# Another fixed sequence of slot and stage turns in a fused attention and feed-forward kernel

## The chip, the cores and the metric

The kernel runs on one core of one Trainium2 chip. The metric is device time in microseconds (us) of one execution; the time before is the median of three runs. A core has five engines that run their own instruction streams in order and meet through semaphores: TensorE (PE in the profile, with its weight loads as PEld), VectorE (DVE), ScalarE (ACT), GpSimd (POOL) and SyncE (SP), which here issues the loads and stores of the steady part. Any wait in a stream holds everything behind it in that stream.

## What is computed

The input x is 128 sequences of 32 tokens with 512 features: 4096 tokens, in 32 tiles of 128 tokens. Cut to what matters:

```python
x = x + attn(cond(x))              # cond: x @ w_eff.T, weights quantised to a codebook plus a low-rank part
x = x + ffn(cond2(x))              # cond2: base product plus experts of rank 16, gated by the top 2 of 8

# attn: layer norm; rounding to 8 bits; q, k, v with weights rounded to -1, 0, 1; rope;
#       32 heads over 8 key groups, softmax over the 32 tokens of a sequence; rounding; output product
# ffn:  RMS norm; rounding to 8 bits; gate and up (1376 wide) with 8-bit weights; silu(gate) * up;
#       rounding; down product
```

All weights are prepared once, ahead of the tiles (about the first 116 us).

## The kernel before

A tile of 128 tokens goes through 32 stages, from `cond` to `out` (the tuple `STAGES`). Four tiles are in flight, one in each of four slots; a slot has its own buffers and two PSUM banks. Eight tiles pass through each slot one after another. Within a stage each engine has its own piece of code, in the functions `stage(s, k, it)` that every engine's block defines: for instance `router` is eight matmuls on PE, then steps L780 to L790 on DVE and an exponential on ACT; `gates` is L793 to L805 on DVE alone; `hg_T` is a transpose on PE that needs L805; `rms` is L813 to L824 on DVE; `hidden0` to `hidden2` are L833 and L837 on DVE and a multiply (L387) on POOL; `gate_up0` to `gate_up2` are two matmul groups on PE, emptied by L828 and L830 on DVE; `down` is eleven matmuls, then L852 on DVE; `out` is an add (L390) on POOL and the store from SP; `cond` is the load of `xT` from SP and eight matmuls (L924) on PE.

What sets the order is a string of 128 digits, `TURNS`: each digit is a slot, and means that this slot does its next stage. `ENTER` says at which stage each slot stands at turn 0. From the two, `ORDER` is built as a list of (slot, stage, ahead), where `ahead` is 1 once the slot has gone past `out` and is on its next tile. All five engines issue their pieces of the stages in this one order (`rounds`), so the order in an engine's stream is the order of the turns in which that engine has a piece. A pass through the 128 turns is one stage of each kind for each slot. The first two passes are written out (in the first only the turns with `ahead` 1 exist), six are a loop on each engine (`Fori`), and the last has only the turns with `ahead` 0.

SP issues, in the order of the turns, `out`'s store after POOL's add, and `cond`'s two loads; a load that stands behind a store waits until that store's data are ready.

Of the kernel before, what the change touches and what calls it, by code (L numbers as in the profile page):

```python
# [5 lines left out]
def adaln_attn_ffn_kernel(nc, d):  # L6
# [37 lines left out]
    with ctx:  # L44
# [123 lines left out]
        def phase(name, *ns):  # L168
            group, out, before = sems(name), [], 0
            for n in ns:  # L170
# [33 lines left out]

        TURNS = ("2112301231202031203103021301131223120210320130323012031201323120"
                 "2132231002332132302123211023031023110301230311203210300130302010")
        ENTER = (15, 9, 1, 7)
        ORDER, nxt = [], list(ENTER)  # L210
        for turn_of in map(int, TURNS):
            ORDER.append((turn_of, STAGES[nxt[turn_of] % len(STAGES)], nxt[turn_of] // len(STAGES)))
# [897 lines left out]
```

## Time and profile before

| | |
|---|---|
| time, median of three runs | 1128.04 us (1126.25 to 1131.81) |
| span of the profiled execution | 1129.8 us |
| TensorE busy | 949.8 us, 84% |
| VectorE busy | 898.6 us, 80% |
| ScalarE busy | 530.0 us, 47% |
| GpSimd busy | 396.9 us, 35% |
| instructions | 16847 |

The rows are of one profiled execution. Busy times are unions of an engine's instructions; a matmul's end is modelled. "Idle before" names what ended an engine's idle time, as inferred from semaphores; "issue" means that nothing in the profile accounts for it. In rows by stretch stand start, end and length, then busy time and instructions of PE, PEld, DVE, ACT and POOL, the mean granted clock of TensorE, the DMA engines' share and GB/s. The granted clock is the share of full speed that TensorE was given. The prologue lasts until 116.3 us; the passes of the loop take between 123.2 and 128.0 us each.

### The profile page before, as it was taken

The page shows a single profiled execution, that of the slowest core. Times are in us where ns is not written, and L with a number is a line of the kernel's source. Part 1 is how long each engine was busy: PE and PEld are TensorE (multiplying, and loading weights), DVE is VectorE, ACT ScalarE, POOL GpSimd, SP SyncE. Part 2 cuts the span into 40 slices and gives each one's busy share as a digit, 9 for nine tenths or more (in the row PEclk, how much of TensorE's full clock was granted, in tenths as well). Part 3 has the DMA queues.
Part 4 walks back from the last instruction along what each step waited for, and adds up shares of the span by engine and source line. Part 5 has one row for each costly group of instructions (what it writes and reads, how often), then busy time and mean ns, then how long its engine had stood idle before and what let it go on. Part 6 is the DMA issues. An engine that isn't in the chain of part 4 may idle for free.

```text
span 1129.8 us, 16847 instructions
## 1 busy us (share of the span) xinstructions
PE 949.8 (84%) x5741; PEld 550.0 (49%) x5741; DVE 898.6 (80%) x2267; ACT 530.0 (47%) x1001; POOL 396.9 (35%) x354
## 2 busy tenths in 40 slices
PE   4125798989898989989898989889898989898995
PEld 1023365545554555445554555445554555445642
DVE  4975687888787877887788877887888878888784
ACT  2065155444454445444454445445554445444543
POOL 2033232245223532345234532344324432354233
PEclk9655999999999999999999999999999999999999
DMA  8044000020000100020000200010001100020000
GB/s 301 19 147 172 0 1 2 1 84 28 1 1 29 67 19 0 0 84 28 0 0 29 83 1 0 28 56 29 0 0 65 47 1 0 28 71 13 1 10 28
DMA packets 20363, 41.72 MB, mean 37 GB/s; under 512 B 2720, under 2 KB 3264, under 8 KB 19792
## 3 DMA queue, kind: packets, MB, share of 16 engines
q1 hardware_dynamic: 19968, 40.21, 10.3%
q0 software_dynamic: 336, 0.88, 0.3%
q8 instruction: 18, 0.29, 0.1%
q14 instruction: 41, 0.34, 0.1%
HBM read 32.69 MB, written 8.39 MB: 36 GB/s over the span
## 4 chain that ended last, share of the span: by engine, by line
PE 38%; DVE 37%; issue 9%; ACT 6%; DMA 5%; POOL 4%; SPq 1%; DVEq 0%; POOLq 0%; ACTq 0%
PE bank L1011 6%; PE bank L924 6%; PE bank L915 5%; DMA xT<-in_x_T 3%; PE bank L1000 3%; PE bank L949 3%; PE bank L994 2%; PE bank L983 2%; PE bank L1028 2%; DVE small L796 2%; DVE area L830 2%; DVE area L833 2%; DVE small L837 2%; PE bank L970 2%; PE bank L957 2%
## 5 line engine op out<-in xcount | busy, mean ns | idle before, releaser
L387 POOL TENSOR_TENSOR area<-area 128x512 f32<-128x512 f32 (+1 forms) x96 | 114.4, 1192 | 251.4 <-DVE area L833 251.4
L924 PE MATMUL bank<-w_eff,xT 128*128 128x512 f32 x256 | 119.1, 610 | 14.3 <-DMA xT<-in_x_T 13.4
L994 PE MATMUL bank<-w_c,area 128*128 128x512 f32 x256 | 115.1, 592 | 0.0
L526 ACT ACTIVATE area<-area,small 128x512 f32<-128x512 f32 (+1 forms) x96 | 64.6, 673 | 87.2 <-DVE area L828 87.2
L1011 PE MATMUL bank<-w_gate,work_bf 128*128 128x512 bf16 (+1 forms) x384 | 90.0, 357 | 13.7 <-DVE area L828 13.1
L364 POOL TENSOR_TENSOR area<-area 128x640 f32<-128x640 f32 x32 | 49.4, 1545 | 137.0 <-DVE area L741 137.0
L1011 PE MATMUL bank<-w_up,work_bf 128*128 128x512 bf16 (+1 forms) x384 | 90.0, 357 | 0.0
L915 PE MATMUL bank<-consts,area 128*128 128x128 f32 x512 | 74.9, 280 | 12.4 <-ACT area L485 11.8
L1028 PE MATMUL bank<-w_down,area 128*128 128x512 bf16 (+1 forms) x352 | 82.2, 382 | 0.0
L924 PEld LDWEIGHTS bank<-w_eff,xT 128*128 128x128 f32 x256 | 47.2, 194 | 70.2 <-issue 48.1
L915 PEld LDWEIGHTS bank<-consts,area 128*128 128x128 f32 x512 | 59.7, 144 | 24.7 <-ACT area L485 21.9
L828 DVE TENSOR_TENSOR area<-bank,gate_s 128x512 f32<-128x512 f32 (+1 forms) x96 | 60.3, 628 | 13.3 <-PE bank L1011 11.8
L380 POOL TENSOR_TENSOR x<-x,xt 128x512 f32<-128x512 f32 x32 | 40.7, 1271 | 84.0 <-issue 84.0
L994 PEld LDWEIGHTS bank<-w_c,area 128*128 128x128 f32 x256 | 46.3, 190 | 45.9 <-issue 45.9
L367 POOL TENSOR_TENSOR area<-area,consts 128x1024 f32<-128x1024 f32 x32 | 61.1, 1909 | 20.6 <-ACT area L475 20.6
L915 PEld LDWEIGHTS bank<-consts,work 128*128 128x128 f32 x384 | 45.4, 141 | 47.1 <-issue 25.8
L833 DVE SCALAR_TENSOR_TENSOR area<-area 128x512 f32<-128x512 f32 (+1 forms) x96 | 66.0, 688 | 0.0
L1020 PE MATMUL bank<-consts,area 128*128 128x128 f32 (+1 forms) x352 | 51.9, 282 | 16.3 <-ACT area L536 11.1
L915 PE MATMUL bank<-consts,work 128*128 128x128 f32 x384 | 59.5, 277 | 6.2 <-ACT work L466 5.2
L830 DVE TENSOR_TENSOR area<-bank,up_s 128x512 f32<-128x512 f32 (+1 forms) x96 | 60.4, 629 | 4.6 <-PE bank L1011 4.1
L949 PE MATMUL bank<-area 128*32 128x256 f32 x1024 | 61.9, 382 | 1.2 <-POOL area L367 1.2
L1011 PEld LDWEIGHTS bank<-w_gate,work_bf 128*128 128x128 bf16 x384 | 36.6, 100 | 53.7 <-issue 34.0
(194 smaller groups left out, 2080.0 us busy)
## 6 DMA issues: line engine op xcount, KB each, us to landing
xT<-in_x_T SPq DMA_DIRECT2D x32, 256.0 KB, 2.7
xt<-in_x_tok SPq DMA_DIRECT2D x32, 256.0 KB, 3.0
out<-work SPq DMA_DIRECT2D x32, 256.0 KB, 2.0
area<-in_ffn_wd SPq DMA_DIRECT2D x4, 688.0 KB, 6.7
area<-in_ffn_wg SPq DMA_DIRECT2D x10, 256.0 KB, 2.7
area<-in_ffn_wu SPq DMA_DIRECT2D x10, 256.0 KB, 2.9
area<-in_w_qkv SPq DMA_DIRECT2D x1, 1536.0 KB, 15.5
consts<-in_consts SPq DMA_DIRECT2D x1, 1034.0 KB, 5.5
```

Source lines behind the costliest of these rows:

```text
L367: nc.gpsimd.tensor_tensor(k_bd[s].rearrange("p (b g q) -> p b g q", b=NB, g=G), k_T[s].rearrange("p (b q) -> p b q", b=NB).unsqueeze(2).to ...
L387: nc.gpsimd.tensor_tensor(hid_u[s][:, lo:hi], hid_u[s][:, lo:hi], hid_t[s][:, lo:hi], ALU.mult).then_inc(hid_ok.sem[s], 1)
L526: A(hid_t[s][:, lo:hi], hid_g[s][:, lo:hi], ACT.Tanh, scale=deq[s][:, 1:2]).then_inc(gu_tanh.sem[s], 1)
L828: V.tensor_tensor(hid_g[s][:, lo:hi], B[0][:, 0:hi - lo], gate_s[:, lo:hi], ALU.mult).then_inc(gu_sc.sem[s], 1)
L830: V.tensor_tensor(hid_u[s][:, lo:hi], B[1][:, 0:hi - lo], up_s[:, lo:hi], ALU.mult).then_inc(gu_sc.sem[s], 1)
L833: V.scalar_tensor_tensor(hid_t[s][:, lo:hi], hid_t[s][:, lo:hi], 1.0, hid_g[s][:, lo:hi], ALU.add, ALU.mult).then_inc(gu_h.sem[s], gu_h.fu ...
L915: last = TR(dst[:, i * P:(i + 1) * P], src[:, i * P:(i + 1) * P], idn)
L924: last = MM(B[0][:, :], xT[s][:, c, :], w_eff[:, c, :], start=c == 0, stop=c == KC - 1)
L949: last = MM(dst[b * SEQ:(b + 1) * SEQ, :], q_T[s][:, q0:q0 + SEQ], k_bd[s][:, b * 256:(b + 1) * 256], start=True, stop=True, tile_position ...
L994: MM(B[0][:, :], x1T[s][:, c, :], w_c2[:, c, 0:D], start=c == 0, stop=False)
L1011: last = MM(B[j][:, 0:hi - lo], work_bf[s][:, c, :], wt[:, c, lo:hi], start=c == 0, stop=c == KC - 1)
L1028: last = MM(B[1][:, :], hid_bf[s][0:n, f, :], w_down[0:n, f, :], start=f == 0, stop=f == FC - 1)
```

## The change

The diff replaces the two constants. No instruction is added or removed.

```diff
-        TURNS = ("2112301231202031203103021301131223120210320130323012031201323120"
-                 "2132231002332132302123211023031023110301230311203210300130302010")
-        ENTER = (15, 9, 1, 7)
+        TURNS = ("2302013322101202303102311030312310231010302013031012012203123302"
+                 "3120012310321031013102210231020102323301032120312221312302132133")
+        ENTER = (30, 29, 22, 26)
```

With `ENTER` of (30, 29, 22, 26) slot 2 stands at `gate_up0` at turn 0, which before was the case at turn 76. In both orders the slots come to `cond` in the order 0, 1, 3, 2. The first pass now has 107 turns and the last 21, where before they had 32 and 96.

Three places show how the streams move. Buffers carry the slot's number: `work1` and `xT1` are of slot 1, and slot s has the banks 2s and 2s + 1. On PE, from the last part of slot 2's `qkv` to slot 0's `hg_T` (L997), before:

```order
L935 MATMUL bank5<-w_qkv,work_bf2 128x256 x4
L991 MATMUL bank1<-w_c2,area 128x136 x4
L994 MATMUL bank0<-w_c2,area 128x512 x4
L915 MATMUL bank2<-consts,work1 128x128 x4
L940 MATMUL bank5<-consts,area 128x128
L915 MATMUL bank4<-consts,area 128x128 x4
L997 MATMUL bank1<-consts,area 128x128
```

and now:

```order
L935 MATMUL bank5<-w_qkv,work_bf2 128x256 x4
L915 MATMUL bank6<-consts,area 128x128 x4
L915 MATMUL bank7<-consts,area 128x128 x4
L915 MATMUL bank3<-consts,area 128x128 x4
L991 MATMUL bank1<-w_c2,area 128x136 x4
L994 MATMUL bank0<-w_c2,area 128x512 x4
L915 MATMUL bank2<-consts,work1 128x128 x4
L940 MATMUL bank5<-consts,area 128x128
L915 MATMUL bank4<-consts,area 128x128 x4
L970 MATMUL bank6<-area 64x128 x8
L983 MATMUL bank3<-w_o,work_bf1 128x512 x4
L997 MATMUL bank1<-consts,area 128x128
```

`p_T` of slot 3 and `att` of slot 1 have moved ahead of slot 0's `router` (L991, L994), and `pv` of slot 3 (L970) and `o` of slot 1 (L983) between it and `hg_T`.

On PE, from `down` of slot 1 (L1028 into bank 3) to the next `cond` of slot 1 (L924 from `xT1`), before:

```order
L1028 MATMUL bank3<-w_down,area 128x512 x11
L1020 MATMUL bank6<-consts,area 128x128 x4
L1020 MATMUL bank7<-consts,area 128x128 x4
L1020 MATMUL bank6<-consts,area 128x128 x2
L1020 MATMUL bank6<-consts,area 96x128
L1028 MATMUL bank7<-w_down,area 128x512 x11
L924 MATMUL bank2<-w_eff,xT1 128x512 x4
```

and now:

```order
L1028 MATMUL bank3<-w_down,area 128x512 x11
L924 MATMUL bank0<-w_eff,xT0 128x512 x4
L1020 MATMUL bank6<-consts,area 128x128 x4
L1020 MATMUL bank7<-consts,area 128x128 x4
L1020 MATMUL bank6<-consts,area 128x128 x2
L1020 MATMUL bank6<-consts,area 96x128
L1028 MATMUL bank7<-w_down,area 128x512 x11
L924 MATMUL bank2<-w_eff,xT1 128x512 x4
```

`cond` of slot 0 has moved between the two. In the same way `down` of slot 0 now stands between `gate_up0` and `gate_up1` of slot 2, which before followed each other.

On DVE, from the router's L790 of slot 2 to its L805, before:

```order
L790 TENSOR_SCALAR small2<-consts,topi2 128x8
L833 SCALAR_TENSOR_TENSOR area<-area 128x512
L793 SCALAR_TENSOR_TENSOR small2<-consts,topi2,small2 128x8
L796 TENSOR_TENSOR small2<-small2 128x8
L798 TENSOR_REDUCE small2<-small2 128x1
L800 RECIPROCAL small2<-small2 128x1
L803 TENSOR_SCALAR small2<-small2 128x8
L805 TENSOR_TENSOR area<-bank5,small2 128x128
```

and now:

```order
L790 TENSOR_SCALAR small2<-consts,topi2 128x8
L793 SCALAR_TENSOR_TENSOR small2<-consts,topi2,small2 128x8
L796 TENSOR_TENSOR small2<-small2 128x8
L798 TENSOR_REDUCE small2<-small2 128x1
L800 RECIPROCAL small2<-small2 128x1
L803 TENSOR_SCALAR small2<-small2 128x8
L805 TENSOR_TENSOR area<-bank5,small2 128x128
L833 SCALAR_TENSOR_TENSOR area<-area 128x512
```

`hidden0` of slot 1 (L833) has moved behind L805. The order of SP's loads and stores is the same in both.

## Rows read from the trace of the kernel before

**Rows 1.** The page: busy time, and POOL's add of stage o.

```profile
PE 949.8 (84%) x5741; PEld 550.0 (49%) x5741; DVE 898.6 (80%) x2267; ACT 530.0 (47%) x1001; POOL 396.9 (35%) x354
...
L380 POOL TENSOR_TENSOR x<-x,xt 128x512 f32<-128x512 f32 x32 | 40.7, 1271 | 84.0 <-issue 84.0
```

**Rows 2.** Busy time by stretch: two passes of the loop, and the tail.

```profile
533.20:657.80 124.60, 113.05 (x696) 66.14 (x697) 101.81 (x268) 60.83 (x116) 46.46 (x41) 0.99 0.08 26
...
782.80:906.10 123.30, 111.60 (x696) 65.09 (x696) 101.99 (x269) 60.72 (x116) 46.40 (x41) 1.00 0.08 26
...
1097.20:1129.80 32.60, 18.82 (x92) 9.32 (x89) 18.18 (x43) 11.83 (x19) 12.71 (x11) 0.95 0.09 33
```

**Rows 3.** What PE waited for, five passes (408.4 to 1029.2): total, times, longest.

```profile
PE bank L997 <- DVE area L805: 18.0, 15, 2.7
PE bank L924 <- DMA xT<-in_x_T: 8.9, 10, 1.3
PE bank L915 <- ACT area L485: 7.7, 10, 1.3
PE bank L1011 <- DVE area L828: 6.8, 5, 1.4
```

**Rows 4.** Groups on PE, the same five passes (20 tiles): busy, mean ns | idle.

```profile
L1028 PE MATMUL bank<-w_down,area 128*128 128x512 bf16 (+1 forms) x220 | 50.9, 380 | 0.0
...
L983 PE MATMUL bank<-w_o,work_bf 128*128 128x512 bf16 x80 | 22.3, 405 | 0.0
...
L970 PE MATMUL bank<-area 128*64 128x128 f32 x320 | 22.2, 281 | 0.0
```

**Rows 5.** Timeline, slot 0's router and gates (545 to 551): start, length, instruction, idle.

```profile
545.10 1.54 POOL L364 TENSOR_TENSOR area<-area 128x640 f32<-128x640 f32 x1 [9.57 <-DVE area L741]
545.67 1.00 DVE L790 TENSOR_SCALAR small<-consts,topi 128x8 f32<-128x8 f32 x1
546.64 1.04 POOL L373 TENSOR_TENSOR area<-area,consts 128x512 f32<-128x512 f32 x1
547.85 1.91 POOL L367 TENSOR_TENSOR area<-area,consts 128x1024 f32<-128x1024 f32 x1 [0.17 <-ACT area L475]
548.34 1.45 DVE L803 TENSOR_SCALAR small<-small 128x8 f32<-128x8 f32 x1
```

**Rows 6.** Timeline, DVE from slot 0's h_round to slot 2's gates (586 to 596).

```profile
586.42 0.51 DVE L837 TENSOR_REDUCE small<-area 128x1 f32<-128x352 f32 x1
...
588.90 0.68 DVE L813 TENSOR_REDUCE small<-work 128x1 f32<-128x512 f32 x1
...
591.42 0.69 DVE L833 SCALAR_TENSOR_TENSOR area<-area 128x512 f32<-128x512 f32 x1
...
592.28 1.21 DVE L796 TENSOR_TENSOR small<-small 128x8 f32<-128x8 f32 x1
...
593.91 0.23 DVE L803 TENSOR_SCALAR small<-small 128x8 f32<-128x8 f32 x1
594.25 0.29 DVE L805 TENSOR_TENSOR area<-bank,small 128x128 f32<-128x128 f32 x1
```

**Rows 7.** Chain that ended last, around slot 1's cond: start, length, what.

```profile
619.02 1.28 POOL work L390
...
621.01 2.69 DMA xT<-in_x_T
...
623.74 3.71 PE bank L924 x8
```

**Rows 8.** Timeline, PE at slot 2's gate_up1 (600 to 609).

```profile
606.51 1.02 PE L1011 MATMUL bank<-w_gate,work_bf 128*128 128x512 bf16 x4 [1.37 <-DVE area L828]
```

**Rows 9.** Timeline, DVE's first step after a back edge, and after the loop.

```profile
532.39 0.70 DVE L710 BATCH_NORM_STATS2 small<-bank 128x6 f32<-128x512 f32 x1 [2.26 <-issue]
...
1026.17 0.69 DVE L710 BATCH_NORM_STATS2 small<-bank 128x6 f32<-128x512 f32 x1
```

**Rows 10.** Busy time by stretch after slot 0's hg_T wait; columns as in [rows 2].

```profile
550.00:552.80 2.80, 2.56 (x11) 2.22 (x12) 1.66 (x3) 1.22 (x3) 0.00 (x0) 0.50 0.00 0
```

## The prediction

> **What bounds the kernel now.** I read the page's shares first, then busy time by pass, then what TensorE (PE below) waited for, then the timeline at those waits. PE is busy for 84% of the span and VectorE (DVE) for 80% [rows 1]. Inside the steady passes it is tighter: in the pass from 533.2 to 657.8 us PE works 113.05 of 124.6 us, DVE 101.81 [rows 2]. The work that PE must do takes nine tenths of a pass; an order of turns can at most give back the rest, about 11 us a pass.
>
> Where those 11 us go is a short list. Over five passes PE waited 18.0 us for DVE L805 ahead of the transpose of stage hg_T, 8.9 us for DMA xT ahead of cond, 7.7 us for ScalarE (ACT) L485 ahead of p_T and 6.8 us for DVE L828 ahead of gate_up1 [rows 3]: 3.6, 1.8, 1.5 and 1.4 us per pass. The remaining 3 us are gaps inside h_T, which no order of turns moves, and waits under 0.8 us. A second reading of [rows 2]: 696 matmuls take 113.05 us in one pass at a mean clock of 0.99, and 111.60 us in another at 1.00, so a pass with a fall of the clock pays 1.45 us.
>
> I call the slots a, b, c, d in the order in which they enter cond (slots 0, 1, 3, 2).
>
> **What the change is.** Each engine issues the same instructions for each turn; only the turns stand in another order, and the cyclic order is cut elsewhere: turn 0 now lies where turn 76 lay. Up to small shifts the cycles are alike, so I cost the places where a wait stands now, or where a producer and its consumer come closer.
>
> *Slot a's hg_T, 2.7 us now.* In [rows 5] DVE runs the small router steps L790 and L803 for 1.00 and 1.45 us. In slot d the same L803 takes 0.23 us [rows 6]. During the long ones POOL is busy: L364 from 545.10, L373 from 546.64, L367 from 547.85, and each long step ends about when the POOL instruction beside it does. L790, L793 (as long as L790) and L803 together lose 0.77 + 0.77 + 1.22 = 2.76 us, the whole PE wait. In the new order PE does p_T of c and att of b ahead of router, and pv of c and o of b between router and hg_T: pv and o are 22.2/20 + 22.3/20 = 2.2 us [rows 4]. On DVE, att of b comes in ahead of router (about 2 us), but POOL's L364 and L373 then run before router, not beside it. Only L367 can still meet L803, worth 1.22 us. Bounds: 0 to 2.7 us of wait; I take 0.8, near the one-meeting price. Gain 1.9 per pass.
>
> The Trainium skill (SBUF — State Buffer, section "SBUF: two separate sides") says that VectorE and GpSimd share one port pair as an exclusive lock, so the later one is held for the other's whole instruction. The long steps of [rows 5] agree; by that rule the wait would come out near 1.2 or at 0, as L803 meets L367 or not.
>
> *Slots b, c, d at hg_T, 0.9 us together now (3.6 less 2.7).* In b, rms (a reduce of 0.68 us [rows 6] and five steps of 0.15 to 0.21) now stands between router and gates on DVE, and only o (1.1 us) comes in on PE: 0 becomes 0.7 us, bounds 0 to 1.8. In d, z_T and h_T stood between router and hg_T, and now nothing does: some 2.1 us of cover go. On DVE hidden0 of b (L833, 0.69 us) leaves the place between router and gates, and with it POOL's multiply beside which L796 took 1.21 us instead of 0.17 [rows 6]. The stretch from h_round's first step at 586.42 to L805's end at 594.54 shrinks by 0.69 + 1.04 from 8.1 to 6.4 us. I take 1.0 us of wait for d and 0.15 for c: together 1.85, so +0.95.
>
> *gate_up1 of slot d, 1.4 us now.* Nothing stands between gate_up0 and gate_up1 of d, and PE waits 1.37 us until L828 has emptied the bank [rows 8]. Now down of a (50.9/20 = 2.5 us of matmuls [rows 4]) lies between: wait 0, gain 1.4. What is late next is DVE itself, about 2 us behind PE there; the first rival takes that up.
>
> *The x loads ahead of cond, 1.8 us now.* The chain is down, DVE's L852, POOL's add L390 at 619.02, the store's issue on SP, the load of xT behind it in SP's queue (2.69 us), cond at 623.74 [rows 7]. SP's order is unchanged, but PE's is not: cond of a (3.71 us [rows 7]) now stands between b's down and b's cond, where it stood ahead of both, so the wait there, up to 1.3 us [rows 3], is covered. For a, h_T and down of b replace gate_up0 of d and z_T, some 2 us more than now. c's distance stays, and as nothing delays PE ahead of it any more I give it 0.4 of wait. Gain 1.8 - 0.4 = 1.4.
>
> *p_T of slot b, 1.3 us now.* softmax and p_T of b had one o (1.1 us) between them, while ACT did the exponentials, o's eviction and L485 in a row. Now att, cond and att_T lie between. a's p_T grows by 0.25. Gain 1.05.
>
> *New closeness.* x1_T of d follows o of d after one gate_up1 (about 1.75 us), and POOL's add alone takes 1.27 us [rows 1], behind ACT's eviction and, in POOL's queue, hidden2 of a and the power step of c: 0.4 to 1.3 us, I take 0.85. Seven more places come within some tenths: gate_up1 and gate_up2 of a (0.15, 0.25), gate_up2 of c (0.5), att_T of b (0.3), z_T of d (0.3), scores of a (0.2), softmax of b against c (0.1): 1.8. For what I do not see I add 0.6, since each wait that goes lets another come out; 0 to 2.5.
>
> Sum per pass: -1.9 + 0.95 - 1.4 - 1.4 - 1.05 + 0.85 + 1.8 + 0.6 = -1.55 us; each slot has eight tiles, so eight passes: -12.4 us.
>
> **The clock.** Five times in the trace PE's clock falls within 2 us of the end of slot a's wait; [rows 10] shows one, granted 0.50. With the wait under 1 us I expect four of the five falls to go: 4 x 1.45 = -5.8. Bounds 0 and -9.
>
> **The ends.** The fill enters the slots at nearly the same distances as now, so I price it at nothing; three slots that overlap hide each other's latencies, and one bubble more would cost about 2 us. The tail: from gate_up0 of the last d to the end 32.6 us pass, with 18.82 of PE busy [rows 2], so it is a chain of latencies. Now h_round of c and b's down lie ahead of d's last steps, and one more down must fit in: -1.5, bounds -4 and +3.
>
> **Sum against the profiled execution:** 1129.8 - 12.4 - 5.8 - 1.5 = 1110. The median of the runs shown, 1128.04, lies 1.8 below the span, so the forecast is **1109 us**, 1.7% faster.
>
> **The rivals.**
>
> *The cut moves a stall (about 1117).* At the loop's back edge DVE stands still for 2.26 us ahead of L710; on the way out of the loop the same L710 follows with no gap [rows 9]. Now norm of d has slack and hides it. After the change the edge lies ahead of d's gate_up0 evictions, where DVE is behind PE, so about 1.7 us would reach PE in each of five passes: +8.5. Against it: DVE's loop now starts at another address, and its gap may depend on that. The Trainium skill (Runtime: NRT & Kernel Launch, section "Instruction fetch mechanics") says that a taken branch to code outside the fetched window waits until that is fetched by DMA; the gap agrees, and by that rule it stays or goes with where the loop's code falls in blocks.
>
> *It is only a rotation (about 1126, no change).* The cycles are so alike that each wait may merely move to the next consumer, as DVE has only some 20 us free in a pass [rows 2]. Then the ends alone change, by 2 us. Against: two of the waits, xT and gate_up1, get PE work put right behind their producer.
>
> *POOL meets the router in two slots (about 1146, slower).* If POOL's instructions fall beside L790, L793 and L803 in a as now, and in b as well, a's gain of 1.9 goes and b's wait rises from 0.7 to 2.7: 3.9 a pass, 31 us, and the falls of the clock stay, 6 more. From 2.4 us a pass on ((1129 - 1110)/8) such stretching eats the gain. For: which POOL instruction meets which step hangs on tenths. Against: in b POOL has nothing due between lora's power step and o's add.
>
> **How the numbers follow.** Forecast 0.43, edge stall 0.21, rotation 0.19, POOL in two slots 0.17. Half a per cent, 5.6 us, is about what a measurement here can tell from no change. Faster holds the forecast and nearly all of the edge case: 0.63. Same: the rotation and a little of the edge case, 0.20. Slower: 0.17. The forecast's own bounds (hg_T of a 0 or 2.7, the unseen 0 or 2.5, the clock, the tail) reach from 1097 to 1121, the edge case to 1124, the rotation with its half per cent to 1133. The range 1097 to 1134 leaves out most of the slower rival and a little below.
>
> **What would show it.** Right: PE's wait for L805 falls to about 2.6 us a pass, its wait for DMA xT to under 0.5, for L828 ahead of d's gate_up1 to near 0; L803 near 0.23 us in most slots; the clock 1.00 in most passes; a pass about 121.5 us. The edge case: DVE idle at the back edge ahead of its first eviction, and PE waiting over 1 us for L828. Wrong: L790, L793 or L796 at 1 us in several slots, or a new PE wait over 2 us, above all at x1_T of d or hg_T of d.

## The result, and the profile after

The changed kernel takes **1064.86 us** (median of 4 runs, 1063.32 to 1066.53) against 1128.87 of the kernel before in the same comparison: a ratio of 0.944, 95% interval 0.941 to 0.947, so 5.6% faster. The forecast was 1109 us with a range of 1097 to 1134: the direction came, the gain was three times as large, and the time lies outside the range. The profiled execution spans 1061.5 us, 68.3 less than before.

The page of the changed kernel, busy time and one of the DMA queues [rows 1]:

```profile
PE 925.0 (87%) x5661; PEld 547.9 (52%) x5741; DVE 851.3 (80%) x2267; ACT 528.4 (50%) x1001; POOL 398.1 (38%) x354
...
q14 instruction: 16, 0.13, 0.0%
```

The trace lacks 80 of PE's 5741 matmul records, so PE's busy time is shown some us too low. DVE does the same 2267 instructions in 47 us less; 32 of these are the three small steps shown further down. Queue 14 carries instructions, that is, code that an engine fetches: 16 packets, where the kernel before has this row on its page:

```profile
q14 instruction: 41, 0.34, 0.1%
```

Two passes of the changed kernel by stretch; columns and counterpart in [rows 2]:

```profile
565.91:681.55 115.64, 109.70 (x688) 65.39 (x696) 96.42 (x269) 60.59 (x116) 46.57 (x40) 1.00 0.08 27
912.82:1028.29 115.47, 109.70 (x688) 65.45 (x696) 96.43 (x269) 60.59 (x116) 46.52 (x40) 1.00 0.08 27
```

A pass takes 115.6 us at full clock; before, 123.3 at full clock and 124.6 with a fall. That is the whole gain: 7.6 us in each of eight passes are 61 us, and six falls of the clock that are gone, at 1.45 us each, are 8.7. The two make 1.4 us more than the spans differ by; the tail has grown by as much. DVE's busy time in a pass fell from 101.81 us to 96.42.

What PE waited for in five passes (450.24 to 1028.3), to set beside [rows 3]; the view has two more rows, of 0.8 us each and put down to no engine:

```profile
PE bank L1020 <- ACT area L536: 13.0, 20, 1.3
PE bank L915 <- POOL x L380: 5.6, 5, 1.1
PE bank L933 <- ACT work_bf L469: 3.4, 5, 0.7
PE bank L957 <- DVE area L752: 1.8, 5, 0.4
...
PE bank L924 <- DMA xT<-in_x_T: 0.7, 3, 0.3
```

L805, L485 and L828, 32.5 us together before, have left the list, and xT has gone from 8.9 to 0.7. New are POOL's L380 (x1_T of slot 2, 1.1 a pass) and a rise of L536 (inside h_T), of which the same view of before had 6.8 us.

DVE's small router steps over the whole run, first before, then after (busy, mean ns):

```profile
L796 DVE TENSOR_TENSOR small<-small 128x8 f32<-128x8 f32 x32 | 21.9, 684 | 3.4 <-ACT small L510 2.5
...
L803 DVE TENSOR_SCALAR small<-small 128x8 f32<-128x8 f32 x32 | 17.1, 535 | 1.1
...
L790 DVE TENSOR_SCALAR small<-consts,topi 128x8 f32<-128x8 f32 x32 | 13.6, 424 | 1.1
```

```profile
L790 DVE TENSOR_SCALAR small<-consts,topi 128x8 f32<-128x8 f32 x32 | 7.4, 233 | 1.1
L803 DVE TENSOR_SCALAR small<-small 128x8 f32<-128x8 f32 x32 | 7.4, 233 | 1.1
...
L796 DVE TENSOR_TENSOR small<-small 128x8 f32<-128x8 f32 x32 | 5.4, 169 | 2.3 <-ACT small L510 1.3 <-DVE small L793 0.2
```

None of them is stretched any more, in any slot: the means are those of an undisturbed step (L803 in [rows 6]).

Slot 2, where nothing stands between router and hg_T now, in the changed kernel's timeline:

```profile
551.03 1.09 PE L991 MATMUL bank<-w_c,area 128*128 128x136 f32 x8
...
551.96 3.60 PE L994 MATMUL bank<-w_c,area 128*128 128x512 f32 x8
...
552.97 0.16 DVE L780 TENSOR_TENSOR small<-bank,lang 128x8 f32<-128x8 f32 x1
...
555.17 0.29 DVE L805 TENSOR_TENSOR area<-bank,small 128x128 f32<-128x128 f32 x1
...
555.52 0.33 PE L997 MATMUL bank<-consts,area 128*128 128x128 f32 x1
```

The router's logits come from L991, and the other half of the router's own matmuls, L994, runs for 3.60 us after it. DVE's chain from L780 to L805 takes 2.5 us undisturbed. It ends just as PE ends L994, and hg_T starts without a wait. L994 alone is not why: PE has waited 1.12 us ahead of x1_T of slot 2 just before, and experiment 8 shows the same chain beside the same L994 when it has not.

### The profile page after: what moved, and what is told of

Read it like the earlier page. It is cut to its first block, busy times and chain, and to the rows that moved or that the text cites. A ratio compares the mean times of both kernels' runs of the same rounds, so it can differ in the third digit from the quotient of the medians.

```text
span 1061.5 us, 16737 instructions
## 1 busy us (share of the span) xinstructions
PE 925.0 (87%) x5661; PEld 547.9 (52%) x5741; DVE 851.3 (80%) x2267; ACT 528.4 (50%) x1001; POOL 398.1 (38%) x354
## 4 chain that ended last, share of the span: by engine, by line
PE 51%; DVE 26%; issue 10%; POOL 7%; ACT 3%; DMA 3%; SPq 0%; DVEq 0%; POOLq 0%; ACTq 0%
PE bank L1011 8%; PE bank L994 8%; PE bank L915 7%; PE bank L924 5%; PE bank L1028 4%; POOL area L387 3%; PE bank L949 3%; PE bank L957 2%; DVE area L833 2%; PE bank L991 2%; PE bank L1000 2%; DVE small L837 2%; PE bank L983 2%; PE bank L933 2%; PE bank L970 2%
## 5 line engine op out<-in xcount | busy, mean ns | idle before, releaser
L924 PE MATMUL bank<-w_eff,xT 128*128 128x512 f32 x256 | 116.0, 596 | 2.8 <-DMA xT<-in_x_T 1.9
L994 PE MATMUL bank<-w_c,area 128*128 128x512 f32 x256 | 115.1, 592 | 0.0
L526 ACT ACTIVATE area<-area,small 128x512 f32<-128x512 f32 (+1 forms) x96 | 64.5, 672 | 76.6 <-DVE area L828 75.5
L1011 PE MATMUL bank<-w_up,work_bf 128*128 128x512 bf16 (+1 forms) x384 | 90.0, 357 | 0.0
L1011 PE MATMUL bank<-w_gate,work_bf 128*128 128x512 bf16 (+1 forms) x368 | 86.6, 356 | 0.9
L367 POOL TENSOR_TENSOR area<-area,consts 128x1024 f32<-128x1024 f32 x32 | 61.1, 1911 | 65.4 <-ACT area L475 65.4
L837 DVE TENSOR_REDUCE small<-area 128x1 f32<-128x512 f32 (+1 forms) x96 | 59.9, 624 | 28.4 <-POOL area L387 28.4
L1028 PE MATMUL bank<-w_down,area 128*128 128x512 bf16 (+1 forms) x336 | 80.9, 386 | 1.8 <-issue 1.4
L924 PEld LDWEIGHTS bank<-w_eff,xT 128*128 128x128 f32 x256 | 47.1, 190 | 54.5 <-issue 46.5
L1020 PE MATMUL bank<-consts,area 128*128 128x128 f32 (+1 forms) x352 | 51.9, 283 | 26.5 <-ACT area L536 20.4
L915 PE MATMUL bank<-consts,area 128*128 128x128 f32 x512 | 70.7, 273 | 0.6
L994 PEld LDWEIGHTS bank<-w_c,area 128*128 128x128 f32 x256 | 46.3, 190 | 45.9 <-issue 45.9
L380 POOL TENSOR_TENSOR x<-x,xt 128x512 f32<-128x512 f32 x32 | 40.8, 1276 | 72.7 <-issue 72.7
L828 DVE TENSOR_TENSOR area<-bank,gate_s 128x512 f32<-128x512 f32 (+1 forms) x96 | 60.4, 629 | 5.6 <-PE bank L1011 4.8
L833 DVE SCALAR_TENSOR_TENSOR area<-area 128x512 f32<-128x512 f32 (+1 forms) x96 | 64.5, 672 | 0.0
L830 DVE TENSOR_TENSOR area<-bank,up_s 128x512 f32<-128x512 f32 (+1 forms) x96 | 60.3, 628 | 3.3 <-PE bank L1011 2.7
L1020 PEld LDWEIGHTS bank<-consts,area 128*128 128x128 f32 (+1 forms) x352 | 40.0, 142 | 41.8 <-ACT area L536 28.0
L529 ACT ACTIVATE area<-area,small 128x1376 f32<-128x1376 f32 x32 | 46.1, 1440 | 30.6 <-DVE small L849 30.6
```

The costliest lines, as they stand in the source:

```text
L367: nc.gpsimd.tensor_tensor(k_bd[s].rearrange("p (b g q) -> p b g q", b=NB, g=G), k_T[s].rearrange("p (b q) -> p b q", b=NB).unsqueeze(2).to ...
L526: A(hid_t[s][:, lo:hi], hid_g[s][:, lo:hi], ACT.Tanh, scale=deq[s][:, 1:2]).then_inc(gu_tanh.sem[s], 1)
L833: V.scalar_tensor_tensor(hid_t[s][:, lo:hi], hid_t[s][:, lo:hi], 1.0, hid_g[s][:, lo:hi], ALU.add, ALU.mult).then_inc(gu_h.sem[s], gu_h.fu ...
L837: V.tensor_reduce(sm[:, 16 + n:17 + n], hid_u[s][:, lo:hi], AX.X, ALU.max, apply_absolute_value=True).then_inc(h_step.sem[s], 1)
L915: last = TR(dst[:, i * P:(i + 1) * P], src[:, i * P:(i + 1) * P], idn)
L924: last = MM(B[0][:, :], xT[s][:, c, :], w_eff[:, c, :], start=c == 0, stop=c == KC - 1)
```

## The experiments

Three accounts were set against each other. LOCAL: each PE wait is made by the turns right around it, and places add up. COUPLED: DVE is late as a whole, and a wait that goes comes out elsewhere. EDGE: the old waits come from DVE's stall at the loop's back edge, the branch from the end of the loop to its start. Both orders stand at the same stage in all four slots at many turns, so that stretches between such points can be exchanged one by one: the **router region** (x1_T of slot 0 to the second softmax turn of slot 2), the **attention turns** ahead of it (att of slot 0 to norm_round of slot 2), the **down region** (down of slot 0 to norm of slot 1) and the **20 turns** ahead of that. Edits of `TURNS` are shown as slot and stage. Memsets or an added instruction shift later line numbers by 2 or 4. Where times of different experiments are set against each other, these are medians of different comparisons, in which the kernel before lay between 1127.3 and 1131.0 us: such differences hold to some 3 us.

**1. The old order, cut at another turn.**

```diff
-ENTER = (15, 9, 1, 7)        # turn 0: norm of slot 2
+ENTER = (30, 28, 21, 24)     # turn 0: down of slot 0; the same cycle
```

> The old cyclic order, only cut at another turn: the loop now begins at down of slot 0, within four turns of where the changed kernel begins. Three accounts. LOCAL (each PE wait is made by the turns right around it, and the gains of the places add up): the waits stay at 3.6 us a pass for L805, 1.8 for xT, 1.5 for L485, 1.4 for L828; DVE's 2.3 us at the back edge should go, since DVE's loop starts 184 instructions later, nearly as in the changed kernel; its only price was the 0.5 us ahead of y_T in five passes; time 1118 to 1129. EDGE (the stall at the back edge put DVE behind for the rest of the pass and was the cause of the waits): the waits shrink as in the changed kernel, passes of 116 to 118 us, time below 1085. COUPLED (PE waits because DVE runs late as a whole, and a wait that is taken away in one place comes out at the next): as LOCAL here, 1118 to 1129.

1120.56 us, ratio 0.995 (0.993 to 0.996). PE's waits of the whole run are those of the kernel before, which has 28.8 and 13.1 us in these two rows:

```profile
PE bank L997 <- DVE area L805: 28.8, 24, 2.7
PE bank L1011 <- DVE area L828: 12.6, 9, 2.1
```

Queue 14 has 16 packets and DVE no idle time at the edge. So neither the cut nor the stall made the old waits; EDGE falls in that form.

**2. The router region alone.**

```diff
-0x1_T 1pv 2y_T 3softmax 1att 2qkv 0router 2rope 0gates 3softmax_sum 1att_T 2qk_T 0hg_T 3p_T 1o 0lora ...
+1pv 2y_T 3softmax 3softmax_sum 0x1_T 2qkv 3p_T 1att 2rope 0router 0gates 1att_T 2qk_T 3pv 1o 0hg_T ...
```

> The old order and cut; only the 29 turns from x1_T of slot 0 to the second softmax turn of slot 2 stand as in the changed kernel (the routers of slots 0 and 1 with what lies around them). LOCAL: the 2.7 us at slot 0's hg_T go to under 0.3, slot 1 stays at 0; 0.9 us at hg_T of slots 3 and 2, the 1.4 ahead of gate_up1, the 1.8 ahead of cond and the 1.3 ahead of p_T stay; with the falls of the clock behind that wait gone too (1.45 in most passes) about 4 us a pass, time 1092 to 1103. COUPLED: the wait at hg_T goes, but at least half comes out elsewhere (scores, gate_up0, x1_T), time 1110 to 1122. EDGE: no change but the shifted turns, 1120 or more.

1105.31 us, ratio 0.981 (0.979 to 0.983): 22 us. L805's wait falls from 28.8 us to 7.0, with 0.55 and 0.33 a pass left in slots 2 and 3; no pass shows a fall of the clock. But p_T of slot 2 and pv of slot 1, which now come sooner behind their producers, wait:

```profile
PE bank L915 <- ACT area L485: 15.4, 22, 1.3
...
PE bank L997 <- DVE area L805: 7.0, 16, 0.6
...
PE bank L970 <- ACT area L490: 4.7, 8, 0.6
```

LOCAL for the wait itself, a little less than forecast for the time.

**3. The down region alone.**

```diff
-0down 0out 2z_T 3gate_up2 3hidden0 2gate_up0 1h_round 3hidden1 2gate_up1 3hidden2 0cond 2gate_up2 1h_T ... 1down
+2z_T 1h_round 3gate_up2 3hidden0 2gate_up0 3hidden1 0down 2gate_up1 0out 1h_T 3hidden2 3h_round 2gate_up2 2hidden0 1down 0cond
```

> The old order and cut; only the 28 turns from down of slot 0 to norm of slot 1 stand as in the changed kernel: down of slot 0 between gate_up0 and gate_up1 of slot 2, and h_T and down of slot 1 ahead of slot 0's cond. LOCAL: PE's wait for L828 (1.4 a pass) and for DMA xT (1.8) go to under 0.4 together, 2.8 us a pass, hg_T stays at 3.6; time 1103 to 1109. COUPLED: DVE is the later one there, and half of it returns at h_T, y_T or qkv: 1113 to 1121. EDGE: 1120 or more.

1130.34 us, ratio 1.003 (1.002 to 1.005): no gain, which by the time alone would be EDGE. But the two waits do go, which EDGE had not, and another of nearly the same size takes their place: z_T of slot 2 has lost the down of slot 0 that stood ahead of it.

```profile
PE bank L915 <- ACT work L519: 18.6, 8, 2.3
...
PE bank L1011 <- DVE area L828: 1.3, 3, 0.4
...
PE bank L924 <- DMA xT<-in_x_T: 0.2, 1, 0.2
```

Read alone this is COUPLED, beyond its range; experiment 5 tells whether it is.

**4. POOL beside the router, in the changed kernel.**

```diff
+                if k == "gates" and s == 2:
+                    pool.wait_ge(l_exp.sem[s], l_exp.done(it))
+                    nc.gpsimd.tensor_tensor(extra[:, :], ln_g[:, :], ln_g[:, :], ALU.mult)
```

> The changed kernel with one POOL multiply more per tile of slot 2 (128x512, about 1.3 us, its result unused): it starts when ACT's exponential of slot 2's router is done, so beside DVE's steps L796 to L803; POOL stands idle there now. In the changed kernel L805 of slot 2 ends just as PE ends the router's matmuls, with no slack. If POOL holds DVE's small steps as the old trace suggests: one of L796, L798, L800 or L803 takes 1.0 to 1.3 us instead of about 0.2, PE waits 0.9 to 1.2 us for L805 in slot 2 each pass, time 1065 + 8 to 10 = 1072 to 1076, more if the clock falls. If the old wait was only one of order and DVE is not held: the steps keep their 0.16 to 0.23 us, no wait, 1064 to 1066.

1071.66 us, 6.8 more than the changed kernel. Its timeline (L797 is L793 of the others, L1001 is L997):

```profile
560.28 1.04 POOL L384 TENSOR_TENSOR extra<-ln_g 128x512 f32<-128x512 f32 x1 [4.66 <-ACT small L514]
560.32 1.03 DVE L797 SCALAR_TENSOR_TENSOR small<-consts,topi,small 128x8 f32<-128x8 f32 x1
...
562.66 0.33 PE L1001 MATMUL bank<-consts,area 128*128 128x128 f32 x1 [0.77 <-DVE area L809]
```

A DVE step of 0.23 us took 1.03, as long as the POOL multiply that began 0.04 us ahead of it, and 0.77 us of the 0.8 lost came out as PE's wait; over the eight passes that row of PE's waits has 6.4 us. The held step is L793, which the expectation had not named, and the time is just under the low edge of what was expected. The Trainium skill (SBUF — State Buffer, section "SBUF: two separate sides") says that VectorE and GpSimd share a port pair as an exclusive lock, which on VectorE's side concerns operations with two inputs in SBUF or in a 2-port mode; the row agrees, as L793 reads `consts`, `topi` and `small`.

**5. The down region with the 20 turns ahead of it.**

```diff
-2o 0hidden2 3lora 1gate_up1 2x1_T 0h_round ... 2gates 0h_T 2hg_T 1hidden1 3gate_up0 2lora 2rms 3gate_up1 1hidden2 [0down ...]
+0hidden2 3lora 2o 1gate_up1 2x1_T 0h_round ... 2gates 2hg_T ... 2lora 3gate_up0 0h_T 2rms 1hidden2 3gate_up1 [2z_T ...]
```

> The old order and cut; the down region of the last experiment together with the 20 turns ahead of it (hidden2 of slot 0 to gate_up1 of slot 3), which put gate_up0 of slot 3 and h_T of slot 0 between lora and z_T of slot 2. The down region alone had opened a new wait of 2.33 us ahead of that z_T, which ate its 2.8 us. If that wait is a matter of too little PE work between lora and z_T (LOCAL, with neighbours): it goes, the gain of about 3 us and the 0.9 us at hg_T of slots 3 and 2 come out, x1_T of slot 2 costs 1.1 and h_T about 0.9 new: about 2 us a pass, time 1108 to 1116; the 2.7 us at slot 0's hg_T and the falls of the clock stay. If PE waits for a DVE that is late as a whole (COUPLED): within 5 us of the kernel before.

1115.33 us, ratio 0.986 (0.983 to 0.989): 15.6 us, at the upper end. The wait ahead of z_T is gone, L805 is down to 24.5 us, and x1_T pays:

```profile
PE bank L997 <- DVE area L805: 24.5, 16, 2.7
...
PE bank L915 <- POOL x L380: 8.9, 8, 1.1
```

So experiment 3 lacked PE work between lora and z_T: a stretch of turns has its price only together with its neighbours.

**6. The changed kernel with the old router region.** The reverse of experiment 2.

```diff
-1pv 2y_T 3softmax 3softmax_sum 0x1_T 2qkv 3p_T 1att 2rope 0router ...
+0x1_T 1pv 2y_T 3softmax 1att 2qkv 0router 2rope 0gates ...
```

> The changed kernel, in which only the 29 turns from x1_T of slot 0 to the second softmax turn of slot 2 stand as in the old order. LOCAL: the 2.7 us ahead of slot 0's hg_T are back, L790, L793 and L803 stretched beside POOL's L364, L373 and L367 as before, and the clock falls behind it in some passes: 3 to 4 us a pass, time 1088 to 1097. If the wait was there only because DVE ran late over the whole pass, which the rest of the changed order has mended: the chain ends earlier by 1 us or more, time 1065 to 1080.

1123.08 us: almost the whole gain gone, 26 us beyond what was expected.

```profile
PE bank L915 <- POOL x L380: 29.6, 16, 2.6
PE bank L997 <- DVE area L805: 22.0, 9, 2.7
```

The 2.7 us are back as LOCAL has it, DVE late or not. The surplus is a seam, a place where two exchanged pieces meet: the new attention turns end with o of slot 0 and the old region begins with x1_T of slot 0, with only scores of slot 3 between them, 2.6 us of wait in each pass, with falls of the clock behind both.

**7. The changed kernel with DVE's code shifted.**

```diff
+            for _ in range(72):
+                step(V.memset(steps[0][:, 15:16], 0.0))
             dve.wait_ge(ld["consts"], 16)
```

> The changed kernel with 72 one-element memsets ahead of DVE's first step (where DVE waits for loads), so that DVE's loop lies 72 instructions later. If the stall at the back edge hangs on where the loop's code falls in blocks: instruction packets appear in every pass, DVE stands still for 2.3 us at the back edge, ahead of the evictions of slot 2's gate_up0 where DVE is some 1.5 us behind PE, and PE waits 1.1 to 1.7 us for L828 or L830 in five passes: time 1069 to 1076. EDGE (that stall was the cause of the old waits): above 1090. If the place of the code does not matter: no stall, 1064 to 1067 with up to 2 us for a later start.

1071.34 us, 6.5 more. The instruction queue on its page:

```profile
q14 instruction: 41, 0.34, 0.1%
```

What DVE waited for in the run (L830 is L828 of the others):

```profile
DVE area L830 <- issue: 6.9, 5, 1.5
```

72 instructions ahead of the loop bring the packets back and a stall of 1.3 to 1.5 us in each of the five passes behind a branch, at the edge, ahead of DVE's first step of gate_up0 of slot 2. Passes rise from 115.6 to 117.1 us. The time is as expected, the path is not: PE waits only 0.9 us in all for L830, and more inside h_T (24.8 us for L536, 20.4 in the changed kernel) and at x1_T (10.7 for L380 against 8.9).

**8. The changed kernel with o of slot 2 earlier.**

```diff
-0hidden2 3lora 2o 1gate_up1 2x1_T
+2o 0hidden2 3lora 1gate_up1 2x1_T
```

> The changed kernel with o of slot 2 two turns earlier, ahead of hidden2 of slot 0 and lora of slot 3, so that lora and gate_up1 instead of gate_up1 alone lie between o and x1_T of slot 2. LOCAL: PE's wait for POOL L380 (1.1 a pass, 8.9 in all) falls to under 0.3: 1056 to 1059. COUPLED: the time comes out again at hg_T of slot 2 or at h_T of slot 0: 1062 to 1066.

1067.12 us, no gain. The wait for L380 is gone, and hg_T of slot 2 has it:

```profile
PE bank L997 <- DVE area L805: 10.3, 8, 1.6
```

One pass at slot 2, to set beside that of the changed kernel:

```profile
553.39 1.15 PE L991 MATMUL bank<-w_c,area 128*128 128x136 f32 x8
...
554.38 3.60 PE L994 MATMUL bank<-w_c,area 128*128 128x512 f32 x8
...
556.66 0.16 DVE L780 TENSOR_TENSOR small<-bank,lang 128x8 f32<-128x8 f32 x1
...
558.86 0.29 DVE L805 TENSOR_TENSOR area<-bank,small 128x128 f32<-128x128 f32 x1
...
559.21 0.33 PE L997 MATMUL bank<-consts,area 128*128 128x128 f32 x1 [1.24 <-DVE area L805]
```

The chain from L780 to L805 takes the same 2.5 us and L994 the same 3.60, but DVE begins the chain 2.1 us after L991's end; in the changed kernel it was 0.85. Here COUPLED holds, though the time lies 1 us above its range: from 537 to 555 us DVE of the changed kernel is busy for 16.1 of 18 us, so PE gets ahead and waits at the next thing it needs from DVE.

**9. Router region and down region with its 20 turns, old cut.** The edits of 2 and 5 together.

```diff
-[router region and down region with its 20 turns: old]
+[router region and down region with its 20 turns: as in experiments 2 and 5]
```

> The old order and cut, with the router region and the down region with its 20 turns ahead both as in the changed kernel. Alone they gave 22 us (1127.3 to 1105.3) and 15.6 us (1131.0 to 1115.3). LOCAL: they add: 1128 - 38 = 1090, between 1085 and 1095, with no fall of the clock inside a pass, since the 2.7 us wait that the falls follow is gone. COUPLED (DVE's lateness moves on): less than two thirds of the sum, above 1102.

1088.57 us, ratio 0.964 (0.962 to 0.967). The two gains add: 22 + 15.6 against 41.5 measured. At full clock a pass is 119.1 us.

**10. The new order with the old cut.**

```diff
-ENTER = (30, 29, 22, 26)     # turn 0: gate_up0 of slot 2
+ENTER = (12, 8, 0, 7)        # turn 0: softmax of slot 1, five turns from the old cut; the new cycle
```

> The changed kernel's cyclic order, cut at scores of slot 3, five turns from where the old kernel was cut. DVE's loop then begins within 9 instructions of where the old one began, so instruction packets and a stall of 1.3 to 2.5 us are back in each pass. LOCAL: the waits of the changed kernel stay as they are; the stall costs 0 to 1.6 us in five passes and the ends 0 to 4, as the cut alone gave 6.8 us in the old order: 1065 to 1076, I take 1071. EDGE: above 1090.

1091.73 us, 27 more than the changed kernel, which is what EDGE had said. (The cut is at softmax of slot 1, as the edit has it, not at scores of slot 3.) Its page again has 41 packets on queue 14. What PE, and then DVE, waited for in the run:

```profile
PE bank L957 <- DVE area L752: 17.2, 8, 3.2
```

```profile
DVE area L752 <- issue: 14.3, 5, 2.9
```

Two passes by stretch:

```profile
379.41:500.07 120.66, 111.48 (x692) 66.91 (x700) 96.56 (x269) 60.59 (x116) 46.54 (x41) 0.99 0.08 26
500.07:621.84 121.77, 112.59 (x691) 67.30 (x699) 96.56 (x269) 60.59 (x116) 46.52 (x41) 0.97 0.08 26
```

A stall of 2.9 us ahead of the first softmax step of slot 1, DVE's first step behind the edge, which PE waits for at once, and a clock of 0.97 to 0.99 in these passes. It comes in the five passes behind a branch; 5 x 3.2 us of wait and the falls of the clock are the 27.

**11. The changed kernel with the old attention turns and the old router region.**

```diff
-1softmax 0att 1softmax_sum 2cond 0att_T 1p_T 2norm 2norm_round 0o ...
+0att 2cond 0att_T 1softmax 0o 2norm 1softmax_sum 1p_T 2norm_round ...
```

> The changed kernel with the old order in the 29 turns of the routers and also in the 9 turns ahead of them (att of slot 0 to norm_round of slot 2), so that the old o of slot 0 does not stand right ahead of x1_T. With the router region alone put back, 1123 us came out, since o and x1_T of slot 0 met at the seam (2.58 us of wait) beside the 2.72 us at hg_T. LOCAL: no wait at x1_T of slot 0 now; hg_T 2.72, p_T of slot 1 1.35, y_T 0.3, falls of the clock 1.45 in most passes: 5 to 6 us a pass, 1101 to 1112. COUPLED: 1115 or more, some other wait in place of the one at x1_T.

1113.18 us, a little above. No wait at x1_T of slot 0: L380 is back at 8.9 us, L805 has 22.0 and L485 10.1. The seam of experiment 6 is confirmed.

**12. The changed kernel with the old attention turns alone.**

```diff
-1softmax 0att 1softmax_sum 2cond 0att_T 1p_T 2norm 2norm_round 0o
+0att 2cond 0att_T 1softmax 0o 2norm 1softmax_sum 1p_T 2norm_round
```

> The changed kernel with the old order in the 9 turns from att of slot 0 to norm_round of slot 2 alone: p_T of slot 1 has only one o behind its softmax again. LOCAL: PE waits 1.35 us for L485 ahead of it, and, as in the router experiment where the same turns met, 0.6 at pv of slot 1 and 0.2 to 0.4 at p_T of slot 2 and y_T: 2 to 2.9 us a pass, 1081 to 1088. If p_T's wait was a consequence of a late DVE: under 1071.

1086.35 us, as LOCAL has it: 21.5 us for nine turns. PE's waits in the run:

```profile
PE bank L915 <- ACT area L485: 10.1, 8, 1.3
...
PE bank L970 <- ACT area L490: 4.7, 8, 0.6
```

**13. The new order, old cut, DVE's code shifted.** Experiment 10 with the memsets of 7.

```diff
+            for _ in range(72):
+                step(V.memset(steps[0][:, 15:16], 0.0))
```

> The changed cyclic order with the old cut (1091.7 us), and 72 one-element memsets ahead of DVE's first step, so that DVE's loop lies 72 instructions later. With the old cut alone, instruction packets came in every pass, DVE stood still for 2.9 us ahead of L752, PE for 3.2 ahead of softmax of slot 1, and the clock fell behind that. If the stall is the whole of it: no packets in the passes, no idle time ahead of L752, a pass of 115.7 us, no fall of the clock in the loop, 1063 to 1070. If the other cut costs of itself (its fill and tail, or other turns beside the edge): 1080 or more.

1065.04 us: the changed kernel's time to 0.2 us, though the cut is the old one. Queue 14 is back at 16 packets. A pass by stretch:

```profile
612.94:728.53 115.59, 110.44 (x702) 65.46 (x700) 96.39 (x269) 60.60 (x116) 46.53 (x41) 1.00 0.08 27
```

So the 27 us of experiment 10 are the stall and the falls of the clock behind it; the cut itself is worth nothing.

**14. The kernel before, DVE's code shifted.**

```diff
+            for _ in range(72):
+                step(V.memset(steps[0][:, 15:16], 0.0))
```

> The kernel before with the same 72 memsets. In the old order DVE has work in hand at the edge (norm of slot 2): the stall of 2.3 to 2.5 us ahead of L710 goes, and of PE's waits only the 0.5 us ahead of y_T shrinks, in five passes: 1120 to 1127, 2 to 6 us less than before; hg_T 2.7, p_T 1.3, gate_up1 1.4 and xT 1.8 stay. EDGE (the stall made those waits): below 1105.

1120.00 us, ratio 0.992 (0.989 to 0.995), 8.4 us less. What PE waited for in the run (L999 is L997, L1013 is L1011), and a pass at full clock by stretch:

```profile
PE bank L999 <- DVE area L807: 28.8, 24, 2.7
PE bank L1013 <- DVE area L830: 13.1, 9, 2.1
```

```profile
646.14:768.50 122.36, 111.55 (x697) 65.09 (x696) 102.78 (x269) 60.85 (x116) 46.44 (x40) 1.00 0.08 26
```

The same waits without the stall. With 13 this gives the order's own worth, both kernels free of the stall: 1120.0 to 1065.0, **55 us**; the stall is worth 8.4 us in the old order and 26.7 in the new.

**15. The changed kernel, lora of slot 2 between gate_up0 and h_T.**

```diff
-2lora 3gate_up0 0h_T 2rms 1hidden2 3gate_up1
+3gate_up0 2lora 0h_T 2rms 1hidden2 3gate_up1
```

> The changed kernel with lora of slot 2 behind gate_up0 of slot 3 and ahead of h_T of slot 0, where PE waits 1.34 us for ACT's eviction L536, because ACT is in the Tanh of gate_up0, which waits for DVE. With lora's 1.0 us between them that wait falls to 0.3 to 0.5; but between lora and z_T of slot 2 only h_T and gate_up1 are left, and their chain (Square, rms, rounding) took about 4 us: 0.3 to 0.9 of new wait ahead of z_T. LOCAL: 0 to 0.7 us a pass less, 1059 to 1066. If z_T loses as much as in the down experiment (2.3): 1070 or more.

1071.59 us, 6.7 worse, and neither account had it. The wait in h_T shrinks (20.4 to 13.9 us), z_T takes the 0.5 us a pass that was expected, but gate_up0 of slot 3, which lora had covered, waits 0.8 for its z_T's eviction:

```profile
PE bank L1020 <- ACT area L536: 13.9, 31, 0.7
...
PE bank L1011 <- ACT work_bf L522: 6.0, 8, 0.8
PE bank L915 <- ACT work L519: 4.1, 8, 0.5
```

No version tried here beats the changed kernel.

## Why the prediction was right and wrong

It named the right waits and the right direction, and fell short by 6 us a pass and some 3 us of clock. Per pass, waits from the views of five passes over five, in us:

| step of the prediction | forecast | measured |
|---|---|---|
| hg_T of slot a | -1.9 | -2.7 |
| hg_T of slots b, c, d | +0.95 | -0.9 |
| gate_up1 of slot d | -1.4 | -1.4 |
| x loads ahead of cond | -1.4 | -1.6 |
| p_T of b, with that of a | -1.05 | -1.5 |
| x1_T of slot d | +0.85 | +1.1 |
| seven small places and the unseen | +2.4 | h_T +1.2, y_T -0.5, other places some +0.4 |
| PE's own work at full clock | not on the list | -1.1 |
| a pass at full clock | -1.55 | -7.6 |

The rows of the table leave 0.6 us of the 7.6 open: the changed trace lacks matmul records, and its gaps and busy times can't be told apart to better than that.

**The step that failed** is the sum per pass, which adds new waits as if each stood alone: 1.0 us for d under "Slots b, c, d at hg_T" beside 0.85 at x1_T of d. Taken alone the 1.0 was about right: in experiment 8, where x1_T of d does not wait, hg_T of d waits 1.24. In the changed kernel PE waits 1.12 us at x1_T, ahead of the same router; meanwhile DVE works off h_round, and hg_T waits for nothing. Experiment 5, with 1.1 us at x1_T, has no wait at hg_T of d either. So only the earlier of the two waits is paid. There is no margin left: in experiment 4 one POOL multiply of 1.04 us brings 0.77 us of wait.

The other prices at hg_T were not due either. At b "0 becomes 0.7 us" left no slack behind the 0; in the kernel before L805 ends at 563.22 us there and PE comes to hg_T at 564.04, so 0.8 us were in hand, and the added rms uses them up (527.41 and 527.47 now). At a one meeting of L367 and L803 was kept in the sum at 0.8; L367 begins at 516.39, after L803's end at 515.92. With c's 0.15, hg_T is 2.65 of the 6 us a pass; new closeness is 1.3 more, PE's own work 1.1 and p_T 0.4, and 0.6 stay open.

**Mis-sized terms.** "New closeness" was 2.4 us of small sums, and 1.1 came out, at places that were not on the list; "gaps inside h_T, which no order of turns moves" is wrong, they went from 1.4 to 2.6 us a pass, as ACT's Tanh (L526) now stands ahead of its evictions; experiment 15, which moves a turn there, halves the longest of these waits to 0.7 us. The stall at the back edge stood in no term of the sum: experiment 14 has 122.4 us in a pass at full clock without it, so 0.9 of the 7.6 us are its going. PE's own work fell as well: 111.55 us in an undisturbed pass of experiment 14, 110.44 in one of 13, where no matmul record is missing. That it is the refilling of PE after each wait is my reading and was not tried. **The clock**: -5.8 was forecast with four falls gone; six fell inside the passes before and none after, 6 x 1.45 = 8.7. **The ends**: -1.5 was forecast for the tail; from gate_up0 of the last d to the end it now takes 34.0 us (1027.53 to 1061.5) against 32.6, so +1.4.

**What held**: the cause at slot a (experiment 4 makes such a wait at slot 2, 2 takes a's away and 6 puts it back), the places gate_up1, xT, p_T (12 puts it back) and x1_T of d.

**The rivals.** "Only a rotation" is out: experiment 1 is a rotation, and gives 0.5%; experiment 8, though, shows its mechanism where DVE has no room. "POOL in two slots" did not happen. "The cut moves a stall" did not happen as told, but its mechanism is real, and its price was about right for its place: 8.5 us forecast, 6.5 in experiment 7, though PE paid it inside h_T and at x1_T. What the rival missed is that the old stall would go altogether, worth 8.4 us, and that in the new order a stall can cost 27. The Trainium skill (Runtime: NRT & Kernel Launch, section "Instruction fetch mechanics") says that a taken branch to code outside the fetched window waits for a DMA fetch; experiments 7, 10, 13 and 14 agree: 72 instructions more or less bring or take packets and stall alike.

**The sum of parts**: router region 22, down region with its turns 15.6, attention turns 21.5 (measured from the other side), stall 8.4 us: 67.5, against 64.0 in all. Two short stretches in which the orders differ as well (13 turns from p_T to att_T of slot 2, 15 from y_T of slot 1 to softmax_sum of slot 0) were not exchanged by themselves; experiments 9 and 12 differ in these and in the cut with its stall, and lie 2.2 us apart. As the stall alone gave 8.4 in the old order, the parts do not add to better than some us.

## What to carry to other kernels

Do not add up new waits of one engine for another that follow each other closely: the earlier one holds the consumer back and gives the producer the time that the later one would have cost. Where a consumer doesn't wait, read how long the producer had been done before you price a longer chain: 0.8 us in hand at slot b made a forecast wait of 0.7 come out at nothing. Exchange an order piece by piece only between points where both orders stand alike, and look at the seams first: a piece that gains nothing alone (experiment 3), or loses twice (6), may be a seam. And before a change of order is judged by its time, look at the instruction packets: the same turns took 1065 or 1092 us by where one engine's loop lay.

## What was not expected of the hardware

A shift of DVE's code by 72 instructions, with no other change to the loop, moved the time by -8.4, +6.5 and -26.7 us. The stall stood ahead of DVE's first step behind the back edge each time, but its length was another: 2.3 to 2.5 us in the old loop, 1.3 to 1.5 us in experiment 7, up to 2.9 us in 10; with 41 packets on queue 14 there was a stall in each pass that came back over the branch, with 16 or 17 none. And the clock, which fell six times inside the passes before, where PE's longest wait is 2.7 us, stayed at 1.00 through the steady passes of the changed kernel, of 9 and of 13, whose waits are 1.3 us at the longest, and of experiment 7, with 1.7; in experiment 10, with one wait of 3.2 us in a pass, it was 0.97 to 0.99. A wait of 2.7 us did not bring a fall each time: the pass of experiment 14 shown above has one, at a clock of 1.00.
